# A 3x3 convolution by row transforms: second products accumulated onto the first in PSUM, one row item made half an image earlier

### Which function is being tuned?

```python
# x: (32, 256, 64, 64) f32, weight: (256, 256, 3, 3) f32
def _L0_conv_ref(x, weight):
    x_hat = jnp.fft.rfftn(x, s=(LL, LL), axes=(-2, -1))          # LL = 65, pad = 1
    w_hat = jnp.fft.rfftn(weight[:, :, ::-1, ::-1], s=(LL, LL), axes=(-2, -1))
    res = jnp.einsum('bihw,oihw->bohw', x_hat, w_hat)
    return jnp.fft.irfftn(res, s=(LL, LL), axes=(-2, -1))[:, :, pad:, pad:]

def _gn(v, G=32, eps=1e-5):                                      # group norm, 8 channels a group
    ...
    return ((g - m) / jnp.sqrt(s + eps)).reshape(v.shape)

x = x + _L0_conv_ref(_gn(x), L0_conv_weight)                     # a same-padded 3x3 convolution
```

### What does the change do?

- For each pair and output half both products now go to one PSUM bank. TensorE makes the first products of both output halves (c = 0, 1), then accumulates the second products onto them; four banks serve the pairs, four the ends.
- ScalarE copies the first product, doubled, into `extra` before the accumulation may start (`first_ready`), and the accumulated sum into `sumdiff` after it (new semaphore `sum_copied`). VectorE's `gather_pair` is one pass for both output halves in SBUF: difference = doubled first product minus the sum (times 1 or 2).
- ScalarE's copies stand at new places in its order; one `square_up` moves into the second half; point 0's rows (`rows_end(u + 1, 0)`) are made in the unit before, ahead of `gather_pair(u, B)`. Point 5's rows stay in their own unit, ahead of `gather_pair(u, A)`.
- In the first unit the order of weight preparation and copies follows suit; `kept(c)` is now `first[:, c]`.

```diff
-    PAIR_BANKS = (((0, 1), (2, 3)), ((4, 5), (0, 1)))
-    END_BANKS = ((2, 3), (4, 5))
+    PAIR_BANKS = ((0, 1), (2, 3))
+    END_BANKS = ((4, 5), (6, 7))
...
-        UNSC = (-4.0, 4.0, 1.0, 2.0, -2.0, 6.0, -6.0)
-        FROM_A, MINUS_A, FROM_B, TWICE_B, MINUS_TWICE_B, FROM_E, MINUS_E = range(7)
+        unsc = sb("unsc", [P, 6, CH], f32)
+        UNSC = (-4.0, -8.0, 1.0, 4.0, 6.0, -6.0)
+        FROM_A, TWICE_A, FROM_B, FOUR_B, FROM_E, MINUS_E = range(6)
...
             def copy_first(u, k, c):
-                bank = prod[:, PAIR_BANKS[k][c][0], :]
-                slot = ((x_done, 2 * u - 1) if c == 0 else (pair_read, 4 * u)) if k == A else \
-                    (pair_read, 4 * u + c + 1)
-                wait_all(act, (first_done, 4 * u + 2 * k + c + 1), slot)
-                ins = nc.scalar.activation(first[:, c, 0, :], bank, ACT.Copy,
-                                           scale=unsc[:, FROM_A if k == A else FROM_B, c:c + 1])
-                if k == B:
-                    ins = nc.scalar.activation(first[:, c, 1, :], bank, ACT.Copy,
-                                               scale=unsc[:, TWICE_B, c:c + 1])
-                ins.then_inc(first_ready, 1)
+                n = 4 * u + 2 * k + c + 1
+                wait_all(act, (first_done, n), (pair_read, 2 * u + k))
+                nc.scalar.activation(extra[:, c, :], prod[:, PAIR_BANKS[k][c], :], ACT.Copy,
+                                     scale=unsc[:, TWICE_A if k == A else FOUR_B, c:c + 1]).then_inc(first_ready, 1)
+            def copy_sum(u, k, c):
+                wait_all(act, (pair_done, 4 * u + 2 * k + c + 1),
+                         (fours_added, u) if k == A else (rows_added, u + 1))
+                nc.scalar.activation(sumdiff[:, c, :, 0, :],
+                                     prod[:, PAIR_BANKS[k][c], :].rearrange("p (t w) -> p t w", w=W), ACT.Copy,
+                                     scale=unsc[:, FROM_A if k == A else FROM_B, c:c + 1]).then_inc(sum_copied, 1)
             def keep_inner(u, c):
                 b0 = END_BANKS[c][0]
                 m = prod[:, b0:b0 + 2, :].rearrange("p j (s n) -> p j s n", s=2)
                 f = kept(c)[:, :, :].rearrange("p j (s n) -> p j s n", s=2)
-                wait_all(act, (inner_done, 2 * u + c + 1),
-                         (pair_read, 4 * u + 3) if c == 0 else (x_done, 2 * u))
+                wait_all(act, (inner_done, 2 * u + c + 1), (x_done, 2 * u + c - 1))
                 nc.scalar.activation(f[:, :, 0, :], m[:, :, 1, :], ACT.Copy, scale=unsc[:, MINUS_E, c:c + 1])
                 nc.scalar.activation(f[:, :, 1, :], m[:, :, 0, :], ACT.Copy,
                                      scale=unsc[:, FROM_E, c:c + 1]).then_inc(inner_kept, 1)
                 u = 2 * i + h
                 stats = not last
                 ahead = not (last and h == 1)
+                copy_first(u, A, 0)
+                if h == 1 and stats:
+                    square_up(i + 1, 1 - par, 1)
+                    copy_first(u, A, 1)
+                    root_up(i + 1)
+                minus_high(u, E0)
+                high(u, E0)
+                if not (h == 1 and stats):
+                    copy_first(u, A, 1)
                 if h == 0 and stats:
                     add_up(i + 1, 1 - par, 0, 0)
-                copy_first(u, A, 0)
-                minus_high(u, E0)
-                if h == 1 and stats:
-                    root_up(i + 1)
-                high(u, E0)
-                if h == 0 and stats:
-                    add_up(i + 1, 1 - par, 0, 1)
-                copy_first(u, A, 1)
-                minus_high(u, E5)
+                copy_sum(u, A, 0)
                 if h == 1 and stats:
                     norm_edges(i + 1, 0)
                     norm_rows(i + 1, 1 - par, 0, 0)
-                high(u, E5)
+                else:
+                    minus_high(u, E5)
+                    high(u, E5)
+                copy_sum(u, A, 1)
+                if h == 0 and stats:
+                    add_up(i + 1, 1 - par, 0, 1)
                 if h == 1 and stats:
                     norm_rows(i + 1, 1 - par, 0, 1)
+                copy_first(u, B, 0)
                 if h == 0 and stats:
                     add_up(i + 1, 1 - par, 1, 0)
-                copy_first(u, B, 0)
+                if h == 1 and stats:
+                    minus_high(u, E5)
+                    high(u, E5)
+                copy_first(u, B, 1)
                 if h == 0 and stats:
                     add_up(i + 1, 1 - par, 1, 1)
                 if ahead:
                     minus_high(u + 1, A)
+                copy_sum(u, B, 0)
+                if ahead:
                     high(u + 1, A)
-                copy_first(u, B, 1)
+                copy_sum(u, B, 1)
                 keep_inner(u, 0)
                 keep_inner(u, 1)
+                if h == 0 and stats:
+                    square_up(i + 1, 1 - par, 0)
                 if ahead:
                     minus_high(u + 1, B)
                     high(u + 1, B)
-                if h == 0 and stats:
-                    square_up(i + 1, 1 - par, 0)
-                    square_up(i + 1, 1 - par, 1)
...
-            def pair(u, k, c, first_unit=False):
-                if first_unit and c == 0 and k == A:
+            def pair(u, k, first_unit=False):
+                if first_unit and k == A:
                     pe.wait_ge(u_ready, 2)
-                if first_unit and c == 0 and k == B:
+                elif first_unit:
                     for n in range(2):
                         pe.wait_ge(u_added[n], 16)
-                halves = first_unit and k == A and c == 0
-                if c == 0 and not halves:
+                if not (first_unit and k == A):
                     wait_all(pe, (hi_ready, 4 * u + k + 1), fine_ready(u, k))
-                if k == A:
-                    free = (pair_read, 4 * u) if c == 0 else (end_read, 2 * u - 1)
-                else:
-                    free = (end_read, 2 * u) if c == 0 else (pair_read, 4 * u + 1)
-                wait_all(pe, free)
                 hi, lo = (v[:, k, :].rearrange("p (c t j w) -> p c t j w", c=CH, t=TILES, j=2)
                           for v in (v_hi, v_lo))
                 for b in range(2):
-                    bank = prod[:, PAIR_BANKS[k][c][b], :].rearrange("p (t w) -> p t w", w=W)
-                    n = 0
-                    taps = [(kw, ci) for kw in (1, 0, 2) for ci in range(CH)]
-                    if halves:
-                        taps = [(kw, ci) for ci in range(CH) for kw in (1, 0, 2)]
-                    for kw, ci in taps:
-                        if halves and b == 0 and kw == 1:
-                            pe.wait_ge(lo_made, ci + 1)
-                        o0, o1 = max(0, 1 - kw), W - max(0, kw - 1)
-                        col = (kw * CH + ci) * C + c * P
-                        for w, v in ((u_hi, hi), (u_hi, lo), (u_lo, hi)):
-                            ins = nc.tensor.matmul(bank[:, :, o0:o1], w[:, 2 * k + b, col:col + P],
-                                                   v[:, ci, :, b, o0 + kw - 1:o1 + kw - 1],
-                                                   start=(n == 0), stop=(n == 3 * KW * CH - 1))
-                            n += 1
-                    ins.then_inc(first_done if b == 0 else pair_done, 1)
+                    for c in range(CH):
+                        halves = first_unit and k == A and b == 0 and c == 0
+                        bank = prod[:, PAIR_BANKS[k][c], :].rearrange("p (t w) -> p t w", w=W)
+                        done = 4 * u + 2 * k + c
+                        if b == 0:
+                            wait_all(pe, (sum_copied, done - 3))
+                        else:
+                            wait_all(pe, (first_ready, done + 1))
+                        n = 0
+                        taps = [(kw, ci) for kw in (1, 0, 2) for ci in range(CH)]
+                        if halves:
+                            taps = [(kw, ci) for ci in range(CH) for kw in (1, 0, 2)]
+                        for kw, ci in taps:
+                            if halves and kw == 1:
+                                pe.wait_ge(lo_made, ci + 1)
+                            o0, o1 = max(0, 1 - kw), W - max(0, kw - 1)
+                            col = (kw * CH + ci) * C + c * P
+                            for w, v in ((u_hi, hi), (u_hi, lo), (u_lo, hi)):
+                                ins = nc.tensor.matmul(bank[:, :, o0:o1], w[:, 2 * k + b, col:col + P],
+                                                       v[:, ci, :, b, o0 + kw - 1:o1 + kw - 1],
+                                                       start=(b == 0 and n == 0),
+                                                       stop=(b == 1 and n == 3 * KW * CH - 1),
+                                                       skip_group_check=True)
+                                n += 1
+                        ins.then_inc(first_done if b == 0 else pair_done, 1)
...
```

(78 more changed lines are left out.)

### What does the profiler show before the change?

The page is one execution under the profiler, slowest core; times in us unless marked ns, Lnnn a source line. Parts: engine busy times, 40 slices in busy tenths (PEclk is TensorE's granted clock), DMA queues, the critical chain, the costliest instruction groups (busy, mean ns, idle before and its releaser), DMA issues.

```text
span 2723.8 us, 39216 instructions
## 1 busy us (share of the span) xinstructions
PE 2673.3 (98%) x15396; PEld 1510.4 (55%) x15396; DVE 2553.1 (94%) x2740; ACT 2131.7 (78%) x1875; POOL 225.5 (8%) x272
## 2 busy tenths in 40 slices
PE   3999999999999999999999999999999999999999
PEld 2555555555555555555555555555555555555555
DVE  8899999999999999999999999999999999999997
ACT  7887787777877877877778778778777787787773
POOL 1100000000000000000000000000000000000000
PEclk7999999999999999999999999999999999999999
DMA  5775675665765766756756657667566566576653
GB/s 155 154 178 138 148 174 127 158 171 116 172 165 121 177 143 142 175 128 155 173 115 172 166 120 177 146 140 173 131 154 172 116 170 166 119 177 147 138 116 93
DMA packets 75055, 406.96 MB, mean 149 GB/s; under 512 B 8304, under 2 KB 8816, under 8 KB 41968
## 3 DMA queue, kind: packets, MB, share of 16 engines
q0 software_dynamic: 37840, 135.55, 37.4%
q1 hardware_dynamic: 37152, 270.81, 26.5%
HBM read 136.58 MB, written 134.22 MB: 99 GB/s over the span
## 4 chain that ended last, share of the span: by engine, by line
PE 95%; ACT 1%; DVE 0%; issue 0%; DVEq 0%; ACTq 0%
PE prod L492 71%; PE prod L505 24%; ACT xn L282 0%; ACT xn L266 0%; ACT v_hi L303 0%; DVE xbuf L770 0%; DVE xbuf L762 0%; DVE sumdiff L718 0%; DVE item L641 0%; DVE item L637 0%; DVE diff L698 0%; ACT v_lo L299 0%; ACT first L310 0%; DVE sumdiff L717 0%; DVEq L42 0%
## 5 line engine op out<-in xcount | busy, mean ns | idle before, releaser
L492 PE MATMUL prod<-v_hi,u_hi 128*128 128x504 f16 (+1 forms) x3072 | 1168.2, 380 | 29.2 <-DVE v_lo L669 25.4
L492 PE MATMUL prod<-v_lo,u_hi 128*128 128x504 f16 (+1 forms) x3072 | 1168.2, 380 | 0.0
L492 PE MATMUL prod<-v_hi,u_lo 128*128 128x504 f16 (+1 forms) x3072 | 1168.0, 380 | 0.0
L299 ACT ACTIVATE v_lo<-item 128x2048 f16<-128x2048 f32 x255 | 486.7, 1909 | 310.2 <-DVE item L644 188.4
L505 PE MATMUL prod<-v_hi,ue_hi 128*128 128x256 f16 x2048 | 558.2, 273 | 2.9 <-ACT first L324 1.9
L505 PE MATMUL prod<-v_lo,ue_hi 128*128 128x256 f16 x2048 | 558.2, 273 | 0.0
L505 PE MATMUL prod<-v_hi,ue_lo 128*128 128x256 f16 x2048 | 558.2, 273 | 0.0
L492 PEld LDWEIGHTS prod<-v_hi,u_hi 128*128 128x128 f16 x3072 | 301.3, 98 | 387.1 <-issue 31.7
L492 PEld LDWEIGHTS prod<-v_hi,u_lo 128*128 128x128 f16 x3072 | 301.5, 98 | 364.0 <-issue 2.2
L492 PEld LDWEIGHTS prod<-v_lo,u_hi 128*128 128x128 f16 x3072 | 301.4, 98 | 356.7 <-issue 1.6
L303 ACT ACTIVATE v_hi<-item 128x2048 f16<-128x2048 f32 x255 | 484.0, 1898 | 0.0
(11 more groups left out here) (112 smaller groups left out, 2315.8 us busy)
## 6 DMA issues: line engine op xcount, KB each, us to landing
xbuf<-in_x_dram SPq DMA_DIRECT2D x128, 1024.0 KB, 6.7
out_dram<-xbuf SPq DMA_DIRECT2D x128, 1024.0 KB, 4.3
v_lo<-item POOLq DMA_DIRECT2D x255, 512.0 KB, 6.2
xbuf<-in_L_conv_weight_dram SPq DMA_DIRECT2D x1, 1152.0 KB, 5.2
item<-in_L_conv_weight_dram SPq DMA_DIRECT2D x1, 1152.0 KB, 7.6
ue_lo<-xbuf POOLq DMA_DIRECT2D x2, 256.0 KB, 4.4
u_lo<-v_lo POOLq DMA_DIRECT2D x1, 384.0 KB, 5.0
u_lo<-sumdiff POOLq DMA_DIRECT2D x1, 384.0 KB, 6.8
```

The source lines that it names most:

```text
L299: nc.scalar.activation(v_lo[:, k, :], item[:, k % 2, :], ACT.Copy, scale=-1.0).then_inc(nhi_ready, 1)
L492: ins = nc.tensor.matmul(bank[:, :, o0:o1], w[:, 2 * k + b, col:col + P], v[:, ci, :, b, o0 + kw - 1:o1 + kw - 1], start=(n == 0), stop=(n ...
```

### What were the times without the change?

| what | value |
|---|---|
| time, median of 3 (lowest to highest) | 2727.69 us (2726.26 to 2727.76) |
| the profiled execution: time, span | 2725.61 us, 2723.8 us |
| TensorE busy | 2673.3 us (98%) |
| VectorE busy | 2553.1 us (94%) |
| ScalarE busy | 2131.7 us (78%) |
| TensorE busy in 0-50, 50-100, 100-150 us | 12.84, 46.18, 47.10 us |
| chain that ended last | TensorE 95% |
| low part v_lo<-item: DMA issue to landing, median | 6.2 us |
| longest waits of ScalarE: for the item of A (L644), for the item of an end point (L709) | 188.4 us, 120.9 us in all |

### Did it help?

Change in run time: +6.0%.

The changed kernel takes 2888.09 us (median of 4 runs, 2887.01 to 2892.32) against 2726.98 us before (median of 4): the ratio is 1.0595, with a 95% interval of 1.0581 to 1.0608. It is 161 us slower.

The account below looks back on a forecast made before the run. The prediction took a VectorE-ScalarE loop to bound the kernel: 75 + 4.4 + 7 + 2 = 88, less about 1, so 87 us an image against TensorE's 83. 31 images times 4 us gave 2852, stated as 2850 us, range 2785 to 2890.

Parts of the forecast that it names:

- TensorE bounds the kernel before and can gain nothing: Steady stretch, 150 to 2650 us: TensorE always busy, no matmul removed; gain possible only in some 7 us of start idle.
- An image becomes a VectorE-ScalarE loop longer than TensorE's 83 us: Each image: VectorE and ScalarE hand work back and forth, taking 87 us against TensorE's 83.
- 75 us of VectorE's own work: VectorE, each image: 83.2 minus 2.3 idle, minus 10.7 for PSUM reads, plus 4.9 for four SBUF passes.
- 4.4 us of waiting in the first half: VectorE before its pass over A: waits for ScalarE's last sum copy behind both point 5 passes, 1.9 + 1.9 + 0.7.
- 7 in the second: Second half: chain from variance to last sum copy takes about 9 us, VectorE's own 2 already counted; 7 added.
- The 1 us taken off for overlaps: VectorE-ScalarE loop, each image: about 1 us subtracted for overlapped pipeline ends.
- Landings of low parts: Item buffers: refilled only once the low part lands, 6.2 us after issue; about 2 us more an image.
- 125 us: Whole run: predicted loss of some 125 us, from 31 images times 4 us.
- TensorE waits in the second half for the copy ahead of B's second product: Second half: that copy stands behind the normalisation in ScalarE's queue, so TensorE waits; no separate size given.
- The way to the other side, a loop below 83 us: Whole run: landings and copies overlap better than counted, start idle goes; 2720 us; chance of faster 0.08.

### Why was the prediction right, and where it was too small?

**Main cause.** The change makes VectorE's and ScalarE's in-order queues hand work to each other in both halves of each image, with VectorE idle meanwhile. VectorE's pass over a pair's sums needs the later of two sum copies by ScalarE, and these were placed behind ScalarE work that VectorE had only just made possible. With ScalarE's sum copies of pair A moved ahead of that work, the variance moved ahead of point 5's rows, one sum over x moved behind an item pass and B's first copies moved earlier, and all else as changed, the kernel took 2737.61 us: 150 of the 161 us lost came back. The sum copies alone brought 68 us (2820.49), the variance alone 53 us (2835.56), the sum over x alone 43 us (2845.25), and B's first copies alone nothing (2886.96). Whether the first three do without the fourth was not tested. The accumulation in one PSUM bank is in all of these kernels, so it is not what cost the 150 us.

The forecast was 2850 us, in a range of 2785 to 2890. The mechanism held, but the time is 38 us above the forecast and only 2 us below the upper bound; that it fell inside is partly luck, as one of the four runs took 2892.32 us.

**TensorE bounds the kernel before and can gain nothing: right.** It was busy for 2500 of 2500 us in the steady stretch, and the change takes no matmul away. Its matmuls also did not get slower by accumulating onto a bank: the mean row is 381 ns against 380. The 188 us of work that VectorE was spared brought nothing, as that engine was not the limit.

**An image becomes a VectorE-ScalarE loop longer than TensorE's 83 us: right.** The sum was 75 us of VectorE's own work, 4.4 us of waiting in the first half, 7 in the second, 2 for landings, less 1 for overlaps: 87.4 us, counted as 87. (The first half's 1.9 + 1.9 + 0.7 make 4.5 and not 4.4; 4.42 was measured.) One image of the trace has 74.2 + 4.4 + 6.5 (6.18 and 0.27) + 3.4 = 88.5 us; the median is 88.1. The own work came out too high as only 2.3 us of idle time in an image of the kernel before were taken off; its timeline has 0.60 us more, which makes it 74.5:

```profile
1450.92 1.22 DVE L637 SCALAR_TENSOR_TENSOR item<-xn 128x1024 f32<-128x1024 f32 x1 [0.60 <-ACT xn L286]
```

The 1 us taken off for overlaps does not show in the trace.

**Landings of low parts, 2 us an image: too small, and the largest error of the sum.** It was 3.4 us: 1.44 for the low part that stands behind a pass and a square, which the forecast named, and 1.95 for that of item A in the first half, which it did not. The pass over A starts 2.1 us after VectorE has made the item, as a sum over x stands ahead of it in ScalarE's queue and waits for its input load:

```profile
1413.47 1.91 ACT L262 ACTIVATE xbuf<-xbuf 128x2048 f32<-128x2048 f32 x1 [3.22 <-DMA xbuf<-in_x_dram]
1415.29 0.19 ACT L262 ACTIVATION_READ_ACCUMULATOR xbuf<-xbuf 128x1 f32 x1
1415.38 1.90 ACT L301 ACTIVATE v_lo<-item 128x2048 f16<-128x2048 f32 x1
```

VectorE had the item ready at 1413.33 us. In the kernel before, ScalarE waited 1.2 us in all for loads, and here 157.9. With that sum moved behind the pass the kernel took 2845.25 us, 43 us less. So 125 us became 161: an image is 4.9 us longer in the median and not 4, one image is 5 us longer still, as VectorE waits 5.92 us in it for a landing, and the start adds a few.

**TensorE waits in the second half for the copy ahead of B's second product: right, and not a cause.** It waited 1.83 us there in the same image. With B's first copies moved ahead of the normalisation and of point 5's last pass, and nothing else, that wait fell to 1.02 us, others grew, and the time stayed (2886.96 us).

**The way to the other side, a loop below 83 us: did not happen** by itself, and is nearly what the kernel with all four orders moved reaches (83.4 us an image, 0.4% above the kernel before).

The Trainium skill, page "PSUM — Partial Sum Buffer", section "Engine vs sequencer instructions", says that the queues of ScalarE and VectorE are strictly first in, first out. By that, the trace agrees: in the second half TensorE began the accumulated product of A's second output half at 1440.36 us and needs 3.9 us for one, and its sum copy started at 1450.42, behind the passes and the normalisation queued ahead of it.

### What carries over to other kernels?

When two engines run in order and feed each other, add up the loop: one engine's own work plus every stretch in which it can only wait for the other. A change that takes 7% off an engine's busy time can lengthen that loop. Put the copy that another engine waits for ahead of all work that nobody waits for yet, and avoid a wait for a DMA ahead of work on the loop. Find the engine that is on the loop before you count another's waits: TensorE's 112.6 us of waits at its one bank were mostly an effect of the loop. A merged pass (one instruction for two halves) waits for the later half, so its inputs have to be made next to each other.

### What did the runs show of the hardware?

A TensorE wait can bring its clock down, and that can delay an engine which is on the loop. With point 0's rows made back in their own half (2930.80 us), TensorE waits 2.5 to 2.9 us ahead of an accumulation in 19 first halves past 150 us. In ten of them the granted clock falls to half during the wait or within 1.2 us of its end: after the one that ends at 249.56 us the 512-column matmul takes 0.61 us instead of 0.38, and the window from 245 to 255 us has a granted clock of 0.83. In the other nine, as at 790.37 us, the matmul takes 0.39 us and the clock stays, so the length of a wait alone does not tell. All ten images with the drop are long (91.2 to 92.6 us instead of 88.1), and eight of the nine without it are not. What they lose is a wait of VectorE of 3.3 to 4.3 us for a low part to land.

The landing went with the order of two transfers. In the 19 images of 88.1 us that low part's DMA was issued some 1.2 us ahead of an output store and landed in 5.8 to 6.9 us, the store in 7.1 to 7.8; in the 11 long ones it was issued 0.2 to 0.6 us behind the store and landed in 9.9 to 11.2 us, the store in 4.0.

A drop that comes behind such a late landing adds nothing that can be seen: a wait of 3.83 us that ends at 1383.84 us is followed by a matmul of 0.61 us and a granted clock of 0.66 from 1380 to 1390 us, and that image is longer by 2.5 us, which is VectorE's wait of 2.66 us for the landing before it.

In the kernel after, the waits of about 1.8 us, one in nearly every image, left the clock at 1.00. Between 100 and 2800 us it fell there twice, in a wait of 4.57 us that ends at 106.54 us and in one of 5.85 us that ends at 1365.02 us. In the kernel before, a wait of 3.82 us ends at 65.29 us; two matmuls of 0.38 us follow, one of 0.50, and from 66.01 us on they take 0.63. The window behind it, with the granted clock third from the right:

```profile
65.00:70.00 5.00, 4.71 (x15) 1.83 (x16) 2.50 (x4) 5.00 (x5) 0.90 (x2) 0.66 0.50 66
```

The Trainium skill, page "TensorE: Matmul & The Clock Gate", Part 1, describes a gate that sets the array's clock to 1.2 or 2.4 GHz by how busy the engine has been; these rows agree with two levels, as matmuls of 512 columns start every 0.22 or every 0.43 us. What decides whether a given wait brings the clock down was not tested.
